# A graph layer's edge stage: fetch requests staged one tile sooner, GpSimd's gates by group and on the q and k product, and result rows written straight to the output

### Which function is being tuned?

```
xn  = layernorm(x)
# graph attention, 8 heads of 32
h     = xn @ W.T
alpha = <h[src], a_src> + <h[dst], a_dst> + <relu(edge_attr @ edge_W.T + edge_b), h[dst]>
alpha = leaky_relu(alpha, 0.2)
attn  = softmax of alpha over the edges of one dst
gnn   = segment_sum(h[src] * attn, dst) + bias
# linear attention over all nodes
q, k, v = split(xn @ W_qkv + b_qkv); q, k centred, squared, normalised (k over the nodes, q over the channels)
mix   = (v + q2 @ (k2.T @ v) / sqrt(N)) @ W_out + b_out
x     = x + gnn + mix
# 8 experts of 256 -> 1024 -> 256, each node goes to its 2 best
xn2 = layernorm(x) * ln_g[e] + ln_b[e]
y_e = gelu(xn2 @ W1[e] + b1[e]) @ W2[e] + b2[e]
out = x + sum over the 2 chosen e of weight_e * y_e
```

### What was edited?

- ScalarE stages the row numbers one tile sooner: in tile t it stages for tile t+3, between the copy of the turned records and the squares, in place of tile t+2 at the tile's head. One staging copy more stands ahead of the loop.
- GpSimd waits, ahead of the record fetch in tile t, for the q and k product of tile t-2 (`qk_mm`). The values of its gates are loaded at the tile's head.
- GpSimd's wait for all messages of tile t-2, ahead of the third group's gathers, becomes one wait for each of the third, fourth and fifth groups: the third needs three groups of messages, the fourth four, the fifth all.
- `acc`, the copy to `out` and the wait for it are gone. The rows go to `out`, and the accumulates too; rows that only pad are beyond the bound N-1 and are dropped.

The core of the diff:

```diff
-    acc = nc.dram_tensor("acc", [NP + 2 * P, C], F32).ap()
...
                             older = None if isinstance(t, int) and t < 2 else groups_before(pool, t - 2)
+                            old = None if older is None else groups_before(pool, t - 1)
+                            rows = None if is_at(t, 0) or is_last(t) else rows_upto(pool, t - 1)
...
                             if not is_last(t):
+                                if not is_at(t, 0):
+                                    gate(pool, qk_mm, t - 1, passed)
                                 gate(pool, staged, t + 2, passed)
                                 if not is_at(t, 0):
-                                    gate(pool, ld_h[1 - b], rows_upto(pool, t - 1), passed)
+                                    gate(pool, ld_h[1 - b], rows, passed)
                                     gate(pool, rec9_ready, t, passed)
                                 fetch_tile(t + 1, 1 - b)
                             for s in range(GS + 2, 2 * GS):
                                 gather(b, s)
-                            if older is not None:
-                                gate(pool, msg_ready, groups_before(pool, t - 1), passed)
 
                             def further(k):
                                 with pool.If(n > k):
+                                    if older is not None and k <= 4:
+                                        gate(pool, msg_ready, old if k == 4 else older + k + 1, passed)
                                     for s in range(GS * k, GS * k + GS):
                                         gather(b, s)
...
                         def tile(t, b):
-                            if not (is_last(t) or is_at(t, NT - 2)):
-                                after(act, ld_rec[b], 8 * (t - b) + 16)
-                                stage(t + 2, b)
...
                                 turned(t + 2, b)
+                            if not (is_last(t) or is_at(t, NT - 2) or is_at(t, NT - 3)):
+                                after(act, ld_rec[1 - b], 8 * (t + b) + 16)
+                                stage(t + 3, 1 - b)
                             squares(t)
...
+                        after(act, ld_rec[0], 16)
+                        stage(2, 0)
...
-                        sp.dma_start(acc[t * P:t * P + P, :], xm[:, t, :]).then_inc(st_x2, 16)
+                        full = min(P, N - t * P)
+                        sp.dma_start(out[t * P:t * P + full, :], xm[0:full, t, :]).then_inc(st_x2, 16)
...
-                    sp.dma_start(out.rearrange("(a b) c -> a (b c)", a=125),
-                                 acc[0:N, :].rearrange("(a b) c -> a (b c)", a=125)).then_inc(st_out, 16)
-                    sp.wait_ge(st_out, 16)
...
-                            pool.indirect_dma_start(acc, bass.IndirectOffsetOnAxis(ap=id_now[:, r:r + 1], axis=0),
-                                                    yo[:, r, :], None, compute_op=ALU.add).then_inc(st_y, 16)
+                            pool.indirect_dma_start(out, bass.IndirectOffsetOnAxis(ap=id_now[:, r:r + 1], axis=0),
+                                                    yo[:, r, :], None, bounds_check=N - 1, oob_is_err=False,
+                                                    compute_op=ALU.add).then_inc(st_y, 16)
```

More of the change, by code:

```diff
@@ L1473, in gps_kernel @@
                     "tmpl_ready", "info_ready", "st_tail", "st_x2"))
-            (ld_b, ld_xr, x_mm, xt_ready, h_mm, gelu_done, y_mm, y_out, st_y, w_used, y_rows, f_dve, st_out, x_read, y_sent) = (
+            (ld_b, ld_xr, x_mm, xt_ready, h_mm, gelu_done, y_mm, y_out, st_y, w_used, y_rows, f_dve, x_read, y_sent) = (
                 sem("f_" + s, rf) for s in ("ld_b", "ld_xr", "x_mm", "xt_ready", "h_mm", "gelu_done", "y_mm", "y_out",
-                                            "st_y", "w_used", "y_rows", "dve", "st_out", "x_read", "y_sent"))
+                                            "st_y", "w_used", "y_rows", "dve", "x_read", "y_sent"))
             ld_q = [sem(f"ld_q{i}", rf) for i in range(QR)]
```

### What does the profiler show before the change?

How to read it: one execution, slowest core, us unless ns; L and a number is a source line. 1 busy time by engine, 2 the same in 40 slices (tenths; PEclk the granted TensorE clock), 3 DMA queues, 4 the chain that set the end, 5 groups by cost and what they waited for, 6 DMA issues and landing times. The chain is left out here.

```text
span 2917.2 us, 34290 instructions
## 1 busy us (share of the span) xinstructions
PE 2098.4 (72%) x8607; PEld 1598.0 (55%) x8608; DVE 1494.7 (51%) x3105; ACT 582.7 (20%) x1504; POOL 1265.9 (43%) x1251
## 2 busy tenths in 40 slices
PE   5894777676666666666655654665399999999995
PEld 3572554454444444444433433554388888888885
DVE  7764676675667766666665656566312211221221
ACT  3551111111111111111101000333222222222221
POOL 5164555555656655566655543044322122222121
PEclk8896777877778877777887766876599999999998
DMA  8573443333333433333333332355232233222224
GB/s 261 191 262 109 117 113 109 108 111 106 111 107 110 115 99 104 109 107 110 107 92 101 100 85 63 114 187 163 96 66 59 40 63 64 37 36 64 64 37 109
DMA packets 184373, 306.88 MB, mean 105 GB/s; under 512 B 31898, under 2 KB 142852, under 8 KB 183492
## 3 DMA queue, kind: packets, MB, share of 16 engines
q0 software_dynamic: 71312, 179.36, 24.1%
q1 hardware_dynamic: 97580, 100.12, 11.2%
q10 hardware_dynamic: 15368, 26.22, 2.7%
HBM read 224.21 MB, written 87.78 MB: 107 GB/s over the span
## 5 line engine op out<-in xcount | busy, mean ns | idle before, releaser
L851 POOL DMA_INDIRECT hbuf<-table,recb x847 | 806.9, 953 | 332.3 <-issue 269.2
L938 PE MATMUL psum<-msg,ident 128*128 128x256 f32 x1840 | 606.6, 484 | 224.1 <-issue 165.7
L938 PEld LDWEIGHTS psum<-msg,ident 128*128 128x128 f32 x1840 | 445.8, 249 | 373.7 <-issue 200.8
L1125 DVE SCALAR_TENSOR_TENSOR prod<-psum,hd 128x1024 f32<-128x1024 f32 x230 | 280.6, 1220 | 517.5 <-DMA erow<-in_erow 471.2
L1577 POOL DMA_INDIRECT acc<-yo,id_now x104 | 161.5, 1553 | 639.8 <-DVE yo L1850 600.7
L1640 PE MATMUL psum<-f_xT,fw 128*128 128x256 f32 x1664 | 380.4, 387 | 32.6 <-issue 18.7
L1640 PEld LDWEIGHTS psum<-f_xT,fw 128*128 128x128 f32 x1664 | 322.4, 195 | 83.4 <-issue 21.8
L1650 PE MATMUL psum<-fw,hT 128*128 128x256 f32 x1664 | 367.8, 379 | 0.0
L1650 PEld LDWEIGHTS psum<-fw,hT 128*128 128x128 f32 x1664 | 312.1, 190 | 40.3
L1691 ACT ACTIVATE hT<-psum,fb 128x256 f32<-128x256 f32 x416 | 195.4, 474 | 600.7 <-PE psum L1640 540.3
L1128 DVE TENSOR_REDUCE al<-prod 128x32 f32<-128x1024 f32 x230 | 280.6, 1220 | 7.9
(11 more groups left out here) (324 smaller groups left out, 2361.2 us busy)
## 6 DMA issues: line engine op xcount, KB each, us to landing
xr<-xs SPq DMA_DIRECT2D x53, 260.0 KB, 2.7
hbuf<-table,recb POOLq DMA_INDIRECT x847
fw<-in_w ACTq DMA_DIRECT2D x12, 1024.0 KB, 7.2
table<-tab SPq DMA_DIRECT2D x49, 136.0 KB
hd<-hperm ACTq DMA_DIRECT2D x49, 136.0 KB
recs<-rec ACTq DMA_DIRECT2D x3, 2216.0 KB
xnd<-xn SPq DMA_DIRECT2D x49, 128.0 KB
xtd<-xT SPq DMA_DIRECT2D x49, 128.0 KB
```

The source lines that it names most:

```text
L851: pool.indirect_dma_start(hbuf[:, b, s, :], None, table, bass.IndirectOffsetOnAxis(ap=rec_i[:, b, s, REC // 2 - 1:REC // 2], axis=0)).then ...
L938: mm = pe.matmul(AC[:, 0:C], ident[:], msg[:, k % MR, s, :], start=(k == 0 and s == 0), stop=False, skip_group_check=True)
L1125: v.scalar_tensor_tensor(out=prod[:, k % 2, :, :], in0=Z[k % 2], scalar=0.0, in1=bc(hd[:, b, 0:C], 1, GS), op0=ALU.max, op1=ALU.mult).then ...
```

### How long did it take before?

| what | value |
|---|---|
| three runs, median | 2921.71 us (2914.71 to 2924.52) |
| the profiled execution | 2918.94 us, span 2917.2 us, mean clock of TensorE 0.826 of full |
| TensorE matmul busy | 2098.4 us, 72% of the span |
| VectorE busy | 1494.7 us, 51% |
| GpSimd busy | 1265.9 us, 43% |
| ScalarE busy | 582.7 us, 20% |
| gathers L851 | 847, mean 953 ns |
| record fetches L847 | 49, mean 949 ns |
| copy out<-acc | 1, 6250 KB, 22.1 us from issue to landing |

### Did it help?

The kernel now needs 2.5% less time.

The changed kernel took 2845.3 us in the median of four runs, the kernel before 2920.35 in the median of four: a ratio of 0.9746 (95% interval 0.9719 to 0.9774), some 75 us. The forecast was 2821, so the side and the order of size came out. Much of the way there did not, as the experiments show.

A forecast was written before the change was run, and what follows sets the result against it. In the edge stage a chain with waits, no full engine, sets the pace; TensorE bounds the feed-forward part. Terms -68 - 23 + 13 - 22.5 = -100.5 us gave 2821 us, own range 2785 to 2855, 8 in 10 2768 to 2905.

The forecast's parts named there:

- Fetch: GpSimd's wait before the record fetch in the edge stage: 2.2 us less in 31 of 40 tiles, 68 us faster.
- The chain behind the signal: Squares, ids copy, staging copy and register load between the product's signal and the fetch: 3.3 us of the 6.58 us wait.
- the prediction's third rival: Edge stage: GpSimd back sooner, product misses the burst in every tile, fetch waits 9.9 us; 2987 us, chance 0.11.
- the 2.2 us: Time taken off each fetch: 1.70 us of ScalarE work and 0.5 us of register load leave its chain.
- the 7.3 us that the product had to spare: At the tile around 1229, the product's lead, three times what is taken; cited for the rival "all of it comes".
- Loads at the head: Two loads between last scatter and first gather, covered by GpSimd's sequencer being ahead: nothing; without cover 40 us slower.
- Gates by group: Waits at gathers on VectorE's messages, from the third group on, should go: 23 us faster, half of 46.
- What is late next: Edge tiles: after short pauses the turned-records copy and product come late; a third of 20 pairs lose 13 us.
- The 4.3 us of pause: GpSimd's mean pause a tile left after the change: 7.7 less 2.2 for the fetch and 1.2 for gates.
- Tail: The copy from acc to out at the program's end, with nothing else running: all 22.5 us go.
- the pause is needed whole: Rival: TensorE's backlog needs GpSimd's full pause, fetch gains are paid back, only the tail is left; 2899 us, chance 0.18.
- the signs that the prediction named: Waits before fetches near 4.3 us, not 6.5; gather waits on messages nearly gone; no 24 us stretch without engines.

The follow-up runs named there:

- the tail alone: The kernel before with only the rows written straight to out and the final copy gone; ratio 0.9955 to the kernel before, 13 us.
- the loads back: The changed kernel with its two hoisted register loads at their old places around the fetch; ratio 1.0006 to the kernel before.
- staging back: The changed kernel with the staging copy at the head of ScalarE's tile again, loads and gates by group kept; ratio 0.9658, again 0.9668, to the kernel before.

### Why was the prediction right, and where it was not?

The time fell within the forecast's own range of 2785 to 2855. That was luck: fetch and gates, which were to bring 91 us, cost 15, and 79 us came from a term that was put at nothing. By its steps:

- **Fetch, 68 us: wrong.** The chain behind the signal did go, but the gain was not there. With the loads at their old places the fetch edits and the gates together are 0.5% slower than the tail alone (1.0006 to 0.9955), some 15 us, and the trace shows the prediction's third rival, the product that misses the burst, at less than its price: waits of 7.5 us in the mean where it had 9.9, and 10 us and more in 11 of 37 where it wanted most tiles. With the loads at the head, sooner staging still costs 0.8%. The step that failed is "a tile's period shrinks by it, if the next product's signal is as early as before": it is not. Giving back the 2.2 us leaves TensorE less of GpSimd's pause (so I read it), and the 7.3 us that the product had to spare in the earlier trace rows were no reserve.
- **Loads at the head, nothing: wrong, and the change's whole gain in the edge stage.** "GpSimd's sequencer is ahead of its DMA work there" was true of three loads. With five, the last two held to one instruction in 1.40 us, it is not, and the gap of 3 to 4.7 us that follows is a pause ahead of the tile's first gathers, which need no product. I had bounded the term at 40 us slower and allowed for no gain; it measured 79 us faster.
- **Gates by group, 23 us: smaller.** 0.9658 with them and staging back against 0.9686 without: 8 us, which the intervals don't tell from nothing.
- **What is late next, 13 us back: the right mechanism, and too small.** I took a third of the pairs, for a loss of 13 us. With the loads back it left nothing of the fetch's 68 us. (The 4.3 us of pause that the term weighs take off the whole of the gates' 46 us, where the sum takes half.)
- **Tail, 22.5 us: mis-sized.** 15.7 by the traces, 13 by the ratio. I had read that nothing ran beside the copy from busy rows, and a drain is not counted as busy.

The rival "the pause is needed whole" came nearest to the truth in words: GpSimd has to stop for TensorE. What no case of mine had is that the pause can be had at a cheaper place. From kernel to kernel the ratios give: tail -13, loads -79, gates -8, sooner staging with the gate on the product +23. That they come to -77 proves nothing, since each is a step in a row that ends at the changed kernel's own ratio. What does bear the loads' part out is the other order: from 1.0006 with the loads back to 0.9736 it is 2.7% again.

Of the signs that the prediction named, the waits at gathers on VectorE's messages did fall (from 41.7 us to 13.6, 420 to 1690). The mean wait before a fetch went to 1.6 us, not 4.3, and of the 24 us without engines 9.1 were left.

The register load's price was weighed against the Trainium skill, page "DMA: Bandwidth & Descriptors", section "Latency and other measured facts", with its floor of about 0.6 us. Where the sequencer is free the trace shows 0.28 us, below that floor; in a burst 0.70. Neither figure is what decided, which is the 1.40 us from one of its instructions to the next.

What stays open is what the gathers hold up. The runs show that after some time in a burst GpSimd's sequencer goes on at one instruction in 1.40 us and TensorE at one matmul in 2.1 to 2.9 us, that TensorE's signals come late, and that both are over some 3 us after the last DMA of GpSimd's burst; what resource it is they do not tell.

### What carries over to other kernels?

Before a wait is shortened, ask what the other engines do in it: here the pause of the engine that seemed to be the bound was what let the others catch up, and the gain lay in having it ahead of work that doesn't depend on them. Instructions that "only" load registers count where an engine's sequencer is held: bound such a term on both sides. And what lies under a transfer at the program's end, drains too, comes to light when the transfer goes.

### What was not expected of the hardware?

- A register load of GpSimd's sequencer took 0.28 us in the median before, and 0.70 with 1.40 from one instruction to the next in a burst of gathers after. With five loads at the head 34 to 39 of some 39 tiles had a gap of 2.8 us or more at the first gather, with four 18 and 15, with three 1 to 4 (420 to 1650 us).
- A signal of TensorE that waited for a burst's end came 3.2 to 3.4 us after the last gather in the two tiles shown, on the product (ScalarE) and on the mark (VectorE) alike, up to 17 us after the matmul. A signal of VectorE in such a burst was not late.
- GpSimd's drain at the program's end took 6.4 us in both traces.
